# Eight probability buffers and a new order of all engines in the cross-attention and feed-forward stage

**Trace summary.** The page is one execution under the profiler, slowest core; times in us unless marked ns, Lnnn a source line. Parts: engine busy times, 40 slices in busy tenths (PEclk is TensorE's granted clock), DMA queues, the critical chain, the costliest instruction groups (busy, mean ns, idle before and its releaser), DMA issues. The chain is left out here.

```text
span 3742.0 us, 63674 instructions
## 1 busy us (share of the span) xinstructions
PE 3438.5 (92%) x19816; PEld 2041.7 (55%) x19846; DVE 2207.1 (59%) x3984; ACT 1741.1 (47%) x4467; POOL 1726.4 (46%) x3100
## 2 busy tenths in 40 slices
PE   5899999999999999999999999999999999677776
PEld 4455555555555555555555555555555555333333
DVE  3555555655555555555555555555555555388887
ACT  2444444444444444444444444444444443355554
POOL 0445555555555554545444445454544454233332
PEclk9999999999999999999999999999999999788887
DMA  3111111112111111112111111121111110400000
GB/s 129 74 51 52 51 52 51 52 41 76 52 48 51 52 51 52 51 59 69 37 48 49 51 51 52 62 74 51 52 51 52 51 51 17 145 23 8 8 8 15
DMA packets 112328, 193.49 MB, mean 52 GB/s; under 512 B 54384, under 2 KB 54512, under 8 KB 101872
## 3 DMA queue, kind: packets, MB, share of 16 engines
q1 hardware_dynamic: 111984, 189.21, 14.9%
HBM read 172.39 MB, written 16.79 MB: 51 GB/s over the span
## 5 line engine op out<-in xcount | busy, mean ns | idle before, releaser
L502 PE MATMUL A<-xt,wqkv_sb 128*128 128x512 f32 x2048 | 986.7, 625 | 11.0 <-DMA cw<-in_convw 9.0
L1014 DVE SCALAR_TENSOR_TENSOR cv<-A,cw,cv 128x511 f32<-128x511 f32 (+2 forms) x768 | 574.0, 747 | 445.6 <-ACT cv L790 427.4
L502 PEld LDWEIGHTS A<-xt,wqkv_sb 128*128 128x128 f32 x2048 | 401.4, 201 | 439.9 <-issue 431.7
L1252 POOL TENSOR_TENSOR gle<-con,cur 128x512 f32<-128x512 f32 x128 | 142.8, 1136 | 1048.6 <-PE A L513 1048.6
L553 PE MATMUL A<-wz_sb,xt 128*128 128x512 f32 x1024 | 460.5, 598 | 33.2 <-DVE b_xacc L1114 25.4
L577 PE MATMUL A<-wout_sb,yT 128*128 128x512 f32 x1024 | 463.7, 595 | 11.1 <-ACT yT L858 11.1
L1279 POOL TENSOR_TENSOR Xs<-Xs,Xd 128x126 f32<-128x126 f32 (+22 forms) x992 | 380.5, 384 | 77.7
L1276 POOL TENSOR_TENSOR Xd<-As,Xs 128x126 f32<-128x126 f32 (+22 forms) x992 | 368.4, 371 | 78.9 <-DVE As L1070 8.2
L804 ACT ACTIVATE th<-cv 128x512 f32<-128x512 f32 x256 | 161.3, 630 | 430.6 <-DVE cv L1014 430.6
L790 ACT ACTIVATE cv<-A,cw 128x512 f32<-128x512 f32 x256 | 175.3, 685 | 363.8 <-PE A L502 349.1
L553 PEld LDWEIGHTS A<-wz_sb,xt 128*128 128x128 f32 x1024 | 190.2, 191 | 275.1 <-issue 247.7
(11 more groups left out here) (183 smaller groups left out, 6368.1 us busy)
## 6 DMA issues: line engine op xcount, KB each, us to landing
wqkv_sb<-in_wqkv SPq DMA_DIRECT2D x64, 1024.0 KB, 6.5
wz_sb<-in_wz SPq DMA_DIRECT2D x32, 1024.0 KB, 7.1
wout_sb<-in_wout SPq DMA_DIRECT2D x32, 1024.0 KB, 6.0
wn<-in_wffn SPq DMA_DIRECT2D x32, 320.0 KB, 3.1
a_x<-in_x SPq DMA_DIRECT2D x4, 1024.0 KB, 5.2
xT_scratch<-xts SPq DMA_DIRECT2D x4, 1024.0 KB, 3.9
xt<-xT_scratch SPq DMA_DIRECT2D x4, 1024.0 KB, 5.0
b_xacc<-in_x SPq DMA_DIRECT2D x4, 1024.0 KB, 5.3
```

The costliest lines, as they stand in the source:

```text
L502: last = pe.matmul(slot(kind, m)[:, :], wqkv_sb[:, k, n * P:(n + 1) * P], xt[:, k, :], start=(k == 0), stop=(k == HC - 1))
L1014: ins = dve.scalar_tensor_tensor(o, slot(kind, m)[:, 0:T - j], cw[:, par, n, TAPS - 1 - j:TAPS - j], o, ALU.mult, ALU.add)
L1252: pool.tensor_tensor(gle[:, c % 2, :, :], le, per_head(cur[:, par, GLOG, c, :]), ALU.mult)\
```

**Old kernel.**

- time, median of 3 runs: 3741.66 us (3735.55 to 3745.87)
- the profiled execution: 3743.84 us, its span 3742.0 us
- mean granted TensorE clock: 0.947
- TensorE busy over the span: 3438.5 us (92%)
- VectorE busy: 2207.1 us (59%)
- ScalarE busy: 1741.1 us (47%)
- GpSimd busy: 1726.4 us (46%)
- from 3302 to 3672 us (370 us of the last stage): TensorE, VectorE, ScalarE, GpSimd busy: about 77%, 86%, 59%, 35%

**Reference program.**

```python
def reference(x, ctx_2048, ...):
    x = x + _L0_attn_ref(_layernorm(x), ...)                      # gated delta rule; not touched
    x = x + _L0_xattn_ref(_layernorm(x), ctx_2048, ctx_2048)      # the last stage begins here
    x = x + _L0_ffn_ref(_layernorm(x), L0_ffn_w1, L0_ffn_w2)
    return x                                                      # (4, 512, 512) f32

def _L0_xattn_ref(q, k, v):      # channels x channels attention: 8 heads of 64 rows of the sequence
    qh, kh, vh = (a.reshape(b * 8, 64, 512) for a in (q, k, v))
    sm = softmax(einsum('bdm,bdn->bmn', qh, kh) / sqrt(64))       # 512 x 512 for each head
    return einsum('bmn,bcn->bcm', sm, vh).reshape(b, c, m)

def _L0_ffn_ref(x, w1, w2):      # ternary weights, activations rounded to 8 bits by row
    h = bitlinear(x, w1)                                          # 512 -> 2048
    h = 0.5 * h * (1 + tanh(GELU_C * (h + 0.044715 * h ** 3)))
    return bitlinear(h, w2)                                       # 2048 -> 512

def bitlinear(x, w):
    s = 127 / max(abs(x), axis=-1)
    return (clip(round(x * s), -128, 127) / s) @ ternary(w).T * scale(w)
```

**Modification.** The probability buffer `Pb` grows from four units to eight, so that an exponential waits for the transposes of eight units back. On all four engines the order of one period is laid anew; the operations themselves are the same. The units 5 to 7 of a tile are transposed at the start of the next period, and the third and fourth block of the first product, with their squares and cubes, also move there. The old orders, removed where "..." stands, are in the listing above.

```diff
--- before.py
+++ after.py
@@ -1387,7 +1387,7 @@
             st2, mv2, ve2, rstd2 = tb("st2", [P, 6]), tb("mv2", [P, 2]), tb("ve2", [P, 1]), tb("rstd2", [P, 1])
             qn = tb("qn", [P, HID])
             nmax, esum, rsum = (tb(n, [P, UN]) for n in ("nmax", "esum", "rsum"))
-            Pb = tb("Pb", [P, 4, 512])
+            Pb = tb("Pb", [P, UN, 512])
             PT = tb("PT", [P, 2, HC, 512])
             xn = tb("xn", [P, HID])
             am1, amc1, rec1, qs1, inv1 = (tb(n, [P, 1]) for n in ("am1", "amc1", "rec1", "qs1", "inv1"))
@@ -1479,7 +1479,7 @@
                     at(pe, "Pn", t, UN, u + 1)
                     at(pe, "PT", t, UN, u)
                     for k in range(HC):
-                        last = pe.transpose(pT[:, k * P:(k + 1) * P], Pb[:, u % 4, k * P:(k + 1) * P], ident)
+                        last = pe.transpose(pT[:, k * P:(k + 1) * P], Pb[:, u, k * P:(k + 1) * P], ident)
                     last.then_inc(sem("T_full"), 1)
 
                 def ctx_by_key(t):
@@ -1541,35 +1541,46 @@
                         last.then_inc(sem("F_full"), 1)
 
                 def period(p):
...
+                    nxt, cur, b, c, d = tile(p, -1), tile(p, 0), tile(p, 1), tile(p, 2), tile(p, 3)
+                    if b is not None:
+                        probabilities(b, 5)
+                    if d is not None:
+                        hq_by_channel(d, 0)
+                    if b is not None:
+                        probabilities(b, 6)
+                    if c is not None:
+                        product1(c, 2)
+                        product1(c, 3)
+                    if b is not None:
+                        probabilities(b, 7)
+                    if cur is not None:
+                        scores(cur, 1)
+                    if d is not None:
+                        hq_by_channel(d, 1)
+                    if b is not None:
+                        values(b)
+                    if cur is not None:
+                        probabilities(cur, 0)
+                        scores(cur, 2)
+                        probabilities(cur, 1)
+                    if d is not None:
+                        product2(d, 0)
+                        product2(d, 1)
+                    if cur is not None:
+                        scores(cur, 3)
+                        probabilities(cur, 2)
+                    if b is not None:
+                        xq_by_channel(b)
+                    if cur is not None:
+                        ctx_by_key(cur)
+                        probabilities(cur, 3)
+                    if b is not None:
+                        product1(b, 0)
+                        product1(b, 1)
+                    if cur is not None:
+                        probabilities(cur, 4)
+                    if nxt is not None:
+                        scores(nxt, 0)
 
                 scores(0, 0)
                 all_periods(pe, period)
@@ -1578,8 +1589,8 @@
             def _(act):
                 def exps(t, u):
                     at(act, "nmax", t, UN, u + 1)
-                    at(act, "T_full", t, UN, u - 3)
-                    act.activation(Pb[:, u % 4, :], pS[u % 2][:, :], ACT.Exp, bias=nmax[:, u:u + 1],
+                    at(act, "T_full", t, UN, u + 1 - UN)
+                    act.activation(Pb[:, u, :], pS[u % 2][:, :], ACT.Exp, bias=nmax[:, u:u + 1],
                                    accum_out=esum[:, u:u + 1]).then_inc(sem("P"), 1)
 
                 def probabilities(t, u):
@@ -1626,41 +1637,58 @@
                     act.activation(ctxs[:, :], row(ctx_all, t), ACT.Copy).then_inc(sem("ctx"), 1)
 
                 def period(p):
...
+                    nxt, cur, b, c, d = tile(p, -1), tile(p, 0), tile(p, 1), tile(p, 2), tile(p, 3)
+                    if c is not None:
+                        tanhs(c, 1)
+                    if cur is not None:
+                        exps(cur, 2)
+                        exps(cur, 3)
+                    if d is not None:
+                        hq_by_channel(d, 1)
+                    if c is not None:
+                        squares(c, 3)
+                    if cur is not None:
+                        probabilities(cur, 0)
+                    if c is not None:
+                        tanhs(c, 2)
+                    if cur is not None:
+                        exps(cur, 4)
+                    if c is not None:
+                        tanhs(c, 3)
+                    if cur is not None:
+                        exps(cur, 5)
+                        probabilities(cur, 1)
+                        probabilities(cur, 2)
+                        exps(cur, 6)
+                    if b is not None:
+                        xq_by_channel(b)
+                    if cur is not None:
+                        ctx_by_key(cur)
+                        probabilities(cur, 3)
+                        exps(cur, 7)
+                    if nxt is not None:
+                        context(nxt)
+                    if cur is not None:
+                        probabilities(cur, 4)
+                        probabilities(cur, 5)
+                    if b is not None:
+                        squares(b, 0)
+                    if nxt is not None:
+                        exps(nxt, 0)
+                    if b is not None:
+                        squares(b, 1)
+                    if nxt is not None:
+                        exps(nxt, 1)
+                    if cur is not None:
+                        probabilities(cur, 6)
+                    if b is not None:
+                        tanhs(b, 0)
+                    if c is not None:
+                        hq_by_channel(c, 0)
+                    if cur is not None:
+                        probabilities(cur, 7)
+                    if b is not None:
+                        squares(b, 2)
 
                 context(0)
                 exps(0, 0)
@@ -1676,7 +1704,7 @@
                 def normalise(t, u):
 
                     at(pool, "rsum", t, UN, u + 1)
-                    pool.tensor_tensor(Pb[:, u % 4, :], Pb[:, u % 4, :], rsum[:, u:u + 1].to_broadcast([P, 512]),
+                    pool.tensor_tensor(Pb[:, u, :], Pb[:, u, :], rsum[:, u:u + 1].to_broadcast([P, 512]),
                                        ALU.mult).then_inc(sem("Pn"), 1)
 
                 def result(t):
@@ -1685,17 +1713,25 @@
                     pool.tensor_tensor(ob[:, :], f[:, :], row(xacc, t), ALU.add).then_inc(sem("ob"), 1)
 
                 def period(p):
...
+                    nxt, cur, b, d = tile(p, -1), tile(p, 0), tile(p, 1), tile(p, 3)
+                    if b is not None:
+                        normalise(b, 7)
+                    if nxt is not None:
+                        rstd(nxt, ve1, rstd1, "1")
+                    if cur is not None:
+                        normalise(cur, 0)
+                        normalise(cur, 1)
+                        normalise(cur, 2)
+                    if b is not None:
+                        rstd(b, ve2, rstd2, "2")
+                    if cur is not None:
+                        normalise(cur, 3)
+                        normalise(cur, 4)
+                        normalise(cur, 5)
+                    if d is not None:
+                        result(d)
+                    if cur is not None:
+                        normalise(cur, 6)
 
                 rstd(0, ve1, rstd1, "1")
                 all_periods(pool, period)
@@ -1805,51 +1841,74 @@
                         .then_inc(sem("f"), 1)
 
                 def period(p):
...
+                    nxt, cur, b, c, d = tile(p, -1), tile(p, 0), tile(p, 1), tile(p, 2), tile(p, 3)
+                    if b is not None:
+                        sum_inverse(b, 7)
+                    if nxt is not None:
+                        statistics(nxt, st1, mv1, ve1, "1", 64.0)
+                    if c is not None:
+                        cube(c, 0)
+                        cube(c, 1)
+                        hidden(c, 2)
+                    if cur is not None:
+                        sum_inverse(cur, 0)
+                        sum_inverse(cur, 1)
+                    if c is not None:
+                        gelu(c, 0)
+                        hidden(c, 3)
+                    if cur is not None:
+                        maximum(cur, 2)
+                        maximum(cur, 3)
+                    if c is not None:
+                        gelu_max(c, 0)
+                        cube(c, 2)
+                    if cur is not None:
+                        sum_inverse(cur, 2)
+                    if c is not None:
+                        gelu(c, 1)
+                    if b is not None:
+                        attended(b)
+                        statistics(b, st2, mv2, ve2, "2", 1.0)
+                    if cur is not None:
+                        maximum(cur, 4)
+                        maximum(cur, 5)
+                        sum_inverse(cur, 3)
+                    if c is not None:
```

(38 more changed lines are left out.)

**After the run.** The edit saved 1.1% of the run time.

| | before | after |
|---|---|---|
| time, median | 3739.55 us (4 runs, 3735.55 to 3745.87) | 3698.88 us (4 runs, 3698.29 to 3706.10) |
| ratio, 95% interval | | 0.9894 (0.9875 to 0.9913) |
| profiled execution, its span | 3743.84, 3742.0 us | 3698.69, 3696.9 us |

The kernel is 40.7 us or 1.1% faster. The two spans differ by more, 45.1 us, as the profiled execution of before lay 4 us above its median.

The account below looks back on a forecast made before the run. VectorE was taken to bound the last stage: 30.7 us a tile less 3.1 of pauses, plus collisions and finer alternation, gives 28.7; 15 repeats x 2.0 = 30 us, 3742 - 30 = 3712 us, range 3696 to 3736.

Parts of the forecast that it names:

- VectorE's listed pauses: Last stage: VectorE's waits before row maxima and first feed-forward product, 18.0 and 12.5 us in 300 us, 3.1 us a tile.
- new collisions and finer alternation: Last stage: two wide quantisations beside GpSimd normalisations may lose 0.5 us each; more frequent switching costs some 0.1 us more.
- 15 repeats: Last stage: some 15 tile periods carry the 2.0 us saving each, 30 us in all.
- The base of 27.6 us a tile: Last stage: VectorE's need per tile without its sizeable pauses, about 27.6 us of the old 30.7 us.
- What collisions with GpSimd bring back: Hidden row's quantisation on VectorE: normalisations on GpSimd fall beside it; the two wide operations may lose 0.5 us each.
- The first fill still waits for weights: Start of the last stage: waiting for weights keeps the fill from gaining, so only some 15 repeats carry the saving.
- The pauses of 3.1 us a tile: Last stage: VectorE's waits before row maxima and first feed-forward product; the 3.1 us should nearly all go.
- The attention output: Last stage: this matrix product was to be done 0.5 to 1 us before VectorE comes to it.
- The ring that the forecast named as its rival: Lagging transposes and weight products delay exponential 5, scores, copies; VectorE waits 4 us or more a tile; 3757 us; slower: 0.09.
- VectorE bounds it: Last stage, repeat of 30.7 us: VectorE was claimed as the limit; ScalarE, waiting 8.7 us a tile, was not.

**Why the prediction was nearly right in sum and missed in its terms.**

**The main cause.** Before, the last stage's period of 30.7 us was set by a ring through all engines: in each period VectorE stopped 3.3 us for scores, for the first feed-forward product and for the attention output (32.8 us in ten tiles). The new order keeps VectorE fed: its period is 27.9 to 28.0 us and its remaining wait 0.4 us. That VectorE's own work is the bound now is shown by two cuts. With 1.9 us a tile of VectorE's work taken out of the new order (row maxima over 64 instead of 512 columns) the kernel lost a further 22 us; with 1.8 us a tile of TensorE's work taken out of it (half of the product of probabilities and context) it lost only 9 to 12 us, where the same cut in the old order gave 32 us. The order alone does it: with the four probability buffers of before the new order took 3697.0 us, the same as with eight (3698.9 us).

**Forecast: 3712 us, 30 us faster; measured 3698.9 us, 40.7 us faster.** The time lies in the range (3696 to 3736) near its low end. The forecast took VectorE as the bound of both orders: the old period less VectorE's listed pauses (27.6 us a tile), plus 1.1 us for new collisions and finer alternation, gave 28.7 us, and 15 repeats of the 2.0 us saved gave 30 us. Three steps were off; in the period two of them partly offset each other, which is luck.

*The base of 27.6 us a tile, taken as work that the new order can't shorten: too high by 1.6 us.* Counted from start to start over ten periods, without the waits that the trace names, VectorE's own time was 27.5 us a tile before and 27.6 after. But 1.6 us of the old figure went away with unchanged operations, and other time took its place. The recorded lengths show where it was. About 0.8 us is overlap: where VectorE goes from one operation to the next without a stop, the second is recorded as starting 0.08 us or so before the first ends, and each stop loses that; 32 of its 56 operations a tile followed so before, 42 after. Some 0.35 us is short idle time that the list of waits leaves out, such as 0.11 us before two of the four blocks of the first product's scaling. And 0.27 us is the collision of one cube with a normalisation on GpSimd (0.95 us instead of 0.68). Together with smaller ones the four blocks of scaling fell from 3.15 to 2.64 us, the four cubes from 2.89 to 2.40 and the eight inverses of the row sums from 0.78 to 0.54.

*What collisions with GpSimd bring back, forecast at 1.0 us a tile: 1.7 us measured.* The two wide roundings of the hidden row took 3.79 us from start to start instead of 2.55, 0.2 us more than forecast. The forecast had normalisations fall beside them; in the trace the first met a normalisation (until 3418.69), and the second the addition that makes the output, which had itself been held up by the first. That the GELU products would also meet normalisations was missed: these four took 3.32 instead of 2.41 us. The rounding of the query had its own meeting before, and it got shorter, 0.70 instead of 1.16 us. In sum 1.24 + 0.91 - 0.46 = 1.7 us. So 27.5 us less 1.6, plus 1.7 and the remaining wait of 0.4, is the new period of 28.0 us, and the 28.7 us that was forecast was 0.7 us too long.

*"The first fill still waits for weights", so only 15 repeats gain: the fill gained most, tile for tile.* From the first context copy to the sixth the old order took 140.5 us (3211.26 to 3351.74) and the new one 121.5 us (3211.52 to 3332.98): 19.0 us in five distances. The next ten gave 307.5 - 279.8 = 27.6 us, and the drain cost 1.3 us more (82.8 to 84.1). The sum is 45.3 us, and the spans of the two profiled executions differ by 45.1. From 3211 to 3325 us VectorE waited 27.0 us for scores before and 18.3 us after, and the list of before names no wait for a weight. The clock was not what the fill gained by: with useless transposes in the old order it was as high in these five distances as in the new order (0.90 against 0.87, and 0.74 before), and they took 137.1 us; with the context transposed and copied early they took 128.2 us, at 0.79.

**What held.** The pauses of 3.1 us a tile for scores and for the first product went altogether. The attention output, which the forecast had put 0.5 to 1 us ahead of its reader, comes 0.3 us behind it in eight of ten tiles and 0.8 in two: 0.4 us a tile, where it was 0.2. The ring that the forecast named as its rival (lagging transposes hold up an exponential, this the scores, these VectorE, 4 us or more a tile) doesn't form: no wait of VectorE for scores is listed after. "VectorE bounds it" holds for the new order alone; in the old one a cut of TensorE's work gave 32 us.

**What was not thought of: TensorE's clock.** The old order let TensorE idle 4.4 us in each period and it then ran 6.4 us at 1.2 GHz, with the next tile's scores in it. Filling that stretch with 28 useless transposes in the old order raised the clock from 0.83 to 0.98 and took 14.4 us off the kernel; its periods wholly at full clock took 29.3 us. That is part of what the new order gains, but it can't be added to the rest: transposing and copying the context early in the old order gave 16.5 us and the same 29.3 us, with the clock at 0.88 in the period looked at. Both cure the same thing, the late scores of the next tile. From there to 27.9 us only the stops inside the period were left, 2.2 us a tile. The new order depends little on the clock: its periods took 27.9 us at a mean clock of 0.93 as at 1.00, and at 0.92, with the slow stretch elsewhere, 28.4 us. What a clock as low as the 0.83 of before would cost it was not tried.

**What to carry to other kernels.**

Where engines in fixed orders hand work round a ring, take one period, lay VectorE's (or whichever engine is fullest) work from start to start, and compare it with the period. The listed waits (3.3 us a tile here) are less than a better order can win: each stop also loses the overlap with the operation before it, and short idle stretches stand in no list (together 1.2 us a tile here). Then count what the new neighbours do to each other: where a GpSimd operation falls beside a VectorE operation that it blocks, charge the rest of the blocking instruction (here 1.7 us a tile more than in the old order). Before paying for more buffers, look whether the new order ever has to wait for the old ones; here none of the gain needed them. And look for the fill of the pipeline: it has the same waits, longer.

**What the runs showed of the hardware.**

- A granted clock of 0.50 (1.2 GHz) followed an idle stretch of TensorE of 4.4 us in every period before. It also came in some periods of after, with no idle stretch over 2.3 us: at 3480 us, behind two stretches of 1.9 and 2.3 us with 4 us of work between them, and that period took 28.4 instead of 27.9 us:

```profile
3476.00:3478.00 2.00, 0.20 (x4) 1.00 0.18 68
3478.00:3480.00 2.00, 1.68 (x14) 0.86 0.17 64
3480.00:3482.00 2.00, 2.00 (x6) 0.50 0.00 0
3482.00:3484.00 2.00, 2.00 (x10) 0.78 0.00 0
```

  (Columns: window, length, TensorE's busy us and count, granted clock, share and GB/s of the DMAs.) The Trainium skill, page "TensorE: Matmul & The Clock Gate", section "What's actually happening", has it that the slow clock is the default state and that activity releases it; the 28 useless transposes that raised the clock from 0.83 to 0.98 agree.
- VectorE's operations with two SBUF inputs (the GELU product, 686 ns alone) also wait for GpSimd, up to 0.84 us, and GpSimd waits for them (0.37 us on a normalisation). So it isn't only the operations with a single input, such as the wide roundings, that collide.
